# A new order of the steady heads' work on TensorE, ScalarE and VectorE

## The diff under test

The three lists of the twelve iterations 1 to 12 are written anew; the lists of iteration 0 have VT0 to VT3 at other places, and that of iteration 13 has its first two items swapped on TensorE. The items themselves are the same.

```diff
-            ORDER = ("SO P4 Z0 SQ Z1 K0 K1 OUT0 Z2 P5 Z3 K2 OUT1 OUT2 P6 P7 LA1 K3 LA2 OUT3 OUT4 LB1 OUT5 LB2 P0 OUT6 "
-                     "U1_0 U1_1 N21_0 N21_1 P1 U2_0 P2 P3 U2_1 VT0 OUT7 O0 VT1 O1 O2 O3 VT2 VT3").split()
-            ORDER_A = ("SQ SO P4 E0 Z0 E1 Z1 P5 E2 Z2 W SK S4 LA1 E3 P6 LA2 Z3 S5 LB1 P7 S6 LB2 U1_0 P0 U1_1 S7 P1 S0 P2 "
-                       "U2_0 U2_1 S1 P3 O0 VT0 O1 VT1 S2 O2 O3 VT2 S3 VT3").split()
-            ORDER_V = ("SO D0 D1 SQ P4 K0 D2 OUT0 K1 P5 OUT1 K2 D3 OUT2 K3 P6 OUT3 OUT4 OUT5 P7 OUT6 N21_0 P0 N21_1 P1 "
-                       "P2 OUT7 P3 O0 O1 O2 O3").split()
+            ORDER = ("P4 Z0 Z1 SO SQ K0 K1 OUT0 Z2 Z3 P5 K2 OUT1 K3 P6 P7 LA1 OUT2 LA2 OUT3 OUT4 LB1 OUT5 OUT6 LB2 P0 P1 "
+                     "U1_0 U1_1 N21_0 N21_1 P2 P3 U2_0 U2_1 VT0 VT1 OUT7 O0 VT2 O1 VT3 O2 O3").split()
+            ORDER_A = ("SQ P4 SO SK E0 Z0 Z1 E1 E2 Z2 Z3 W E3 P5 S4 P6 LA1 LA2 S5 P7 LB1 S6 LB2 P0 S7 P1 U1_0 U1_1 S0 P2 "
+                       "S1 P3 U2_0 U2_1 VT0 VT1 S2 O0 VT2 O1 VT3 S3 O2 O3").split()
+            ORDER_V = ("D0 D1 SO SQ P4 K0 D2 OUT0 K1 D3 K2 K3 OUT1 P5 OUT2 P6 OUT3 OUT4 P7 OUT5 OUT6 P0 N21_0 N21_1 P1 P2 "
+                       "P3 OUT7 O0 O1 O2 O3").split()
...
                 NG - 3: (
-                    ("SO Z0 P4 Z1 SQ Z2 K0 OUT0 K1 OUT1 Z3 K2 P5 K3 P6 OUT2 P7 LA1 OUT3 LA2 OUT4 LB1 OUT5 LB2 P0 OUT6 "
+                    ("Z0 SO P4 Z1 SQ Z2 K0 OUT0 K1 OUT1 Z3 K2 P5 K3 P6 OUT2 P7 LA1 OUT3 LA2 OUT4 LB1 OUT5 LB2 P0 OUT6 "
```

More of the change, by code:

```diff
@@ L864, in build @@
                     ("SQ K0 Z0 K1 Z1 LA1 K2 Z2 LA2 K3 Z3 LB1 P4 LB2 P5 U1_0 U1_1 P6 N21_0 N21_1 P7 U2_0 U2_1 P0 O0 P1 O1 "
-                     "VT0 P2 VT1 P3 O2 O3 VT2 VT3").split(),
-                    ("SQ Z0 Z1 LA1 Z2 LA2 Z3 LB1 W P4 LB2 P5 S4 U1_0 U1_1 SK P6 S5 U2_0 U2_1 P7 S6 P0 S7 O0 P1 S0 O1 VT0 "
-                     "P2 S1 VT1 P3 S2 O2 O3 VT2 S3 VT3").split(),
+                     "P2 VT0 P3 VT1 O2 VT2 VT3 O3").split(),
+                    ("SQ Z0 Z1 LA1 Z2 LA2 Z3 LB1 W P4 LB2 P5 S4 U1_0 U1_1 SK P6 S5 U2_0 U2_1 P7 S6 P0 S7 O0 P1 S0 O1 "
+                     "P2 S1 VT0 P3 S2 VT1 O2 VT2 S3 VT3 O3").split(),
                     ("SQ K0 K1 K2 K3 P4 MIX3 P5 N21_0 N21_1 P6 P7 P0 O0 P1 O1 P2 P3 O2 O3").split(),
```

## What the kernel has to compute

```python
mixed = silu(causal_conv1d(hidden @ w_qkv, conv_w))      # 4 taps
z = hidden @ w_z
q, k, v = split(mixed); q, k = l2norm(q), l2norm(k)
beta = sigmoid(hidden @ w_b)
g = -exp(A_log) * softplus(hidden @ w_a + dt_bias)
def step(St, inp):                                       # over 256 positions
    q_t, k_t, v_t, g_t, b_t = inp
    St = St * exp(g_t)
    v_old = einsum('bhk,bhkv->bhv', k_t, St)
    St = St + k_t[..., None] * ((v_t - v_old) * b_t[..., None])[:, :, None, :]
    return St, einsum('bhk,bhkv->bhv', q_t, St)
core = core * rsqrt(mean(core * core) + EPS) * norm_weight * silu(z)
x + core.reshape(B, S, VDIM) @ w_out + moe(layernorm(x))
```

## The kernel as it stood

| what | value |
|---|---|
| median of three runs | 1079.18 us |
| the profiled execution: its own time, its span | 1081.55 us, 1079.6 us |
| TensorE (PE) busy in the span | 1022.1 us, 95% |
| VectorE (DVE), ScalarE (ACT), GpSimd (POOL) busy | 805.1, 635.2, 522.7 us |
| one steady stretch, 617 to 668 us: PE, DVE, ACT busy of 51 | 49.70, 44.93, 35.95 us |
| ScalarE's square of keys and queries (L1188) starts in successive iterations | 566.30, 617.07, 668.27 us |

### One profiled run, no edit

One profiled execution on the slowest core, in us unless ns is written; L12 is line 12 of the kernel. 1 busy time (PEld: TensorE's weight loads), 2 busy tenths in 40 slices (PEclk: granted clock), 3 DMA queues, 4 the chain that ended last, 5 costly groups with the idle time before them and its releaser, 6 DMA issues.

```text
span 1079.6 us, 22259 instructions
## 1 busy us (share of the span) xinstructions
PE 1022.1 (95%) x8190; PEld 783.0 (73%) x8190; DVE 805.1 (75%) x1469; ACT 635.2 (59%) x1176; POOL 522.7 (48%) x1140
## 2 busy tenths in 40 slices
PE   4999999999999999999999999999999999997997
PEld 3765666677778787878686877777777778685876
DVE  4562422368699889898989898888888789888544
ACT  4441221235576768576777767676767576765642
POOL 4500000387373748374655647383838374755620
PEclk8999999999999999999999999999999899999989
DMA  9952111152405142333243333415151514233121
GB/s 323 398 168 92 45 35 64 58 172 45 118 21 118 51 115 64 102 76 128 38 128 48 119 57 109 103 62 126 41 126 51 115 57 109 66 100 53 28 44 49
DMA packets 183513, 103.16 MB, mean 96 GB/s; under 512 B 155632, under 2 KB 169584, under 8 KB 180080
## 3 DMA queue, kind: packets, MB, share of 16 engines
q1 hardware_dynamic: 181872, 97.55, 32.9%
q0 software_dynamic: 1536, 4.20, 1.1%
HBM read 79.77 MB, written 21.95 MB: 94 GB/s over the span
## 4 chain that ended last, share of the span: by engine, by line
PE 50%; DVE 16%; ACT 7%; issue 4%; POOL 2%; DMA 1%; SPq 0%; DVEq 0%; ACTq 0%
PE rg L1591 8%; DVE nm L1299 6%; PE rg L1558 5%; PE rg L1574 5%; DVE shared_down_or_conv L1262 5%; PE pj L1422 4%; PE pj L1424 4%; PE pj L1423 4%; PE rg L1566 3%; PE rg L1492 3%; ACT vn L1234 2%; PE rg L1575 2%; ACT sqk L1188 2%; DVE hidden_or_decays L1271 2%; PE rg L1537 2%
## 5 line engine op out<-in xcount | busy, mean ns | idle before, releaser
L1089 POOL TENSOR_TENSOR rows<-rows,shared_down_or_conv 128x126 f32<-128x126 f32 (+22 forms) x496 | 189.2, 382 | 225.2 <-DMA shared_down_or_conv<-n_scratch 187.4
L1262 DVE SCALAR_TENSOR_TENSOR shared_down_or_conv<-pj,taps,shared_down_or_conv 128x510 f32<-128x510 f32 x372 | 275.4, 744 | 26.7 <-ACT shared_down_or_conv L1140 17.6
L1092 POOL TENSOR_TENSOR rows<-rows 128x126 f32<-128x126 f32 (+22 forms) x496 | 196.1, 395 | 38.8
L1422 PE MATMUL pj<-xhi,whi 128*128 128x512 f32 x376 | 163.9, 436 | 1.0 <-DVE shared_down_or_conv L1262 1.0
L1299 DVE SCALAR_TENSOR_TENSOR nm<-rg,wneg,hidden_or_decays 128x512 f32<-128x512 f32 (+1 forms) x256 | 139.2, 608 | 14.5 <-PE rg L1494 14.3
L1424 PE MATMUL pj<-xhi,wlo 128*128 128x512 f32 x376 | 149.4, 397 | 0.0
L1423 PE MATMUL pj<-xlo,whi 128*128 128x512 f32 x376 | 149.0, 396 | 0.0
L1140 ACT ACTIVATE shared_down_or_conv<-pj,taps 128x512 f32<-128x512 f32 x124 | 85.2, 687 | 99.4 <-PE pj L1424 97.5
L1591 PE MATMUL rg<-wo,gated 128*128 128x256 f32 x512 | 133.3, 395 | 0.1
L1591 PEld LDWEIGHTS rg<-wo,gated 128*128 128x128 f32 x512 | 96.0, 195 | 15.6 <-issue 1.6
L1422 PEld LDWEIGHTS pj<-xhi,whi 128*128 128x128 f32 x376 | 71.0, 189 | 39.6 <-issue 21.8
(11 more groups left out here) (238 smaller groups left out, 1986.8 us busy)
## 6 DMA issues: line engine op xcount, KB each, us to landing
hidden_or_decays<-eg_scratch SPq DMA_DIRECT2D x16, 1536.0 KB, 8.7
wraw<-w_heads SPq DMA_DIRECT2D x16, 776.0 KB, 4.5
w1a<-w_up SPq DMA_DIRECT2D x9, 1024.0 KB, 10.7
shared_down_or_conv<-n_scratch SPq DMA_DIRECT2D x32, 256.0 KB, 4.0
w2a<-w_down SPq DMA_DIRECT2D x8, 512.0 KB, 12.7
wo<-w_out SPq DMA_DIRECT2D x16, 256.0 KB, 2.6
n_scratch<-nm SPq DMA_DIRECT2D x64, 64.0 KB, 2.0
rt_scratch<-shared_down_or_conv SPq DMA_DIRECT2D x32, 128.0 KB, 2.4
```

The source lines that it names most:

```text
L1089: gp.tensor_tensor(tmp, rb[:, 0:r, t:t + 1].to_broadcast([P, r, w]), nb[:, t:t + 1, t + 1:].to_broadcast([P, r, w]), ALU.mult).then_inc(el ...
L1092: gp.tensor_tensor(rb[:, 0:r, t + 1:], rb[:, 0:r, t + 1:], tmp, ALU.add).then_inc(elim, 1)
L1262: v.scalar_tensor_tensor(out=y, in0=it.pbank[item][:, :, 0:S - s], scalar=taps[par][:, piece(j)[0], KS - 1 - s:KS - s], in1=y, op0=ALU.mul ...
L1422: te.matmul(bank, whi[par][w], xhi[:, k, cols], start=(k == 0), stop=False)
```

## Measured

Run time went up by 3.8%.

The change made the kernel slower: 1120.45 us median (1118.44 to 1127.22, 10 runs) against 1079.32 us (10 runs); the ratio is 1.0384, 95% interval 1.0356 to 1.0412. A ratio leaves out an execution over 1.5% above the fastest of its kernel, which concerns only the one of 1117.55 us in the last experiment.

The account below looks back on a forecast made before the run. TensorE was taken to bound the steady iterations (49.70 of 51 us). Gains of 1.6 us less new waits left 0.8 us an iteration, times twelve 9.6 us: 1069.5 us, range 1060 to 1081.

Parts of the forecast that it names:

- the wait at LA2: TensorE at LA2: a new wait for OUT1's bank or for LA1's copy, 0.1 to 0.3 us an iteration lost.
- the wait at LA1: TensorE at LA1, 0.67 us behind the last piece: taken for the inverted blocks' DMA, to end with an earlier elimination.
- the three gains: TensorE's waits at SQ (about 0.45 us), SO (about 0.5 us) and LA1 (0.67 us) were to go, together 1.6 us an iteration.
- The waits of the key sums (SQ): TensorE at SQ, waiting for the square of keys and queries: about 0.45 us an iteration to be won.
- The third gain: TensorE at SO: with three pieces ahead, no more waiting for the square of O3, about 0.5 us an iteration won.
- The cost at Z2: TensorE at Z2: VectorE frees the bank of P4's convolution too late, 0.6 us an iteration lost.
- The net gain: Over the steady iterations: gains less new waits, 0.8 us an iteration, times twelve 9.6 us.
- The rival that the prediction named: VectorE's backlog holds banks at K3, LB2 and P0: 1.5 us more per iteration, 1088 us; chance of slower 0.12.

Follow-up runs that it names:

- the last experiment: Kernel before, with D3's scans moved between P5 and OUT1 in VectorE's list, into GpSimd's subtraction: 1110.76 us (1101.01 to 1117.55, 6 runs), ratio 1.0291.

## Looking back

### Why the prediction was wrong

I forecast 1069.5 us, faster, and held 1081 us for the upper end. The change took 1120.45 us.

The main cause: in each of the twelve steady iterations the new order lets VectorE start the scans of the last quarter of decays (D3) 0.05 us behind GpSimd's subtraction that makes the next weights' low parts, and the scans are held until that ends. They took 4.54 us instead of 1.26. With only ScalarE's rounding of the next weights, which the subtraction waits for, moved behind the scaling of those decays, and every item of VectorE and TensorE where the change put it, the kernel took 1061.01 us: the collision is worth 59.4 us. With only the scans moved away it took 1074.62 us, 15.2 us of a new wait included. With only the scans moved into the subtraction, the kernel before took 1110.76 us.

- The step that failed is the wait at LA2, the second join of the inverted blocks, which was put at 0.1 to 0.3 us, together with the wait at LA1, the first join, which was to end. TensorE waited 14.6 us at LA2 over the twelve iterations, 1.2 us each, and 16.1 us at LA1, 1.3 us each, against 3.6 us before. Both waits were for banks that VectorE had yet to empty. The sum counts VectorE's evacuations at their durations before (2.1 us for a key product) and has no term for an item that takes longer in its new place, because the new order of VectorE was never laid against GpSimd. The trace before had two signs. While the scans of D0 and D1 ran (616.93 to 619.86), a product of GpSimd on 128x110 took 0.65 us, and the one on 128x108 that began at 620.14 took 0.40 us. And the two scans that began at 885.19 took 2.16 us, beside a GpSimd copy that ran from 885.28 for 1.51 us.
- The delay had a second price, for which the prediction has no term. Behind the gap of 1.34 us before LA1, and in eleven of twelve iterations ahead of the gap before LA2, TensorE fell to half its clock for 6.8 us. With matmuls done twice ahead of both waits, which filled the first and left 0.67 us of the second, and the scans still held, the kernel was 22.5 us faster, 1097.91 us, at a mean clock of 0.995 against 0.960.
- Two of the three gains were real. The waits of the key sums (SQ) for the square of keys and queries went from 14 (5.6 us) to 3 (2.7 us). LA1's wait went when nothing collided. That the inverted blocks' DMA had ended it stays an inference: before, that transfer was issued by 633.2 and LA1 started at 635.82; after, it was issued by 656.5 and LA1 could have gone well before 664.6. The third gain was not there to be had: the prediction counts about 0.5 us an iteration for the sums of squares (SO) no longer waiting for the square of O3, but in the trace before they waited for it only twice, 1.4 us in all. One gain was not counted: 0.3 us ahead of LB2, the last of the four joins, in 14 iterations (4.5 us) became 0.6 us in all.
- The cost at Z2, which takes the bank of P4's convolution, was put at 0.6 us. In the trace after, the gap there is 0.17 to 0.26 us in eight iterations and 0.75 to 1.36 us in four, 0.45 us in the mean; in that of the 1061.01 us kernel the mean is 0.35 us.
- The net gain was put at 0.8 us an iteration; without the collision it is 18.4 us over twelve, 1.5 us each. So the reordering itself was forecast with the right sign and about half its size, and partly by luck, since one of its three gains was not there and another gain was. The waits that went at SQ, LA1 and LB2, less those that came at Z2, are about 8 us of the 18.4; what the rest is stays open.
- The rival that the prediction named, VectorE's backlog holding banks, would have needed the evacuations in a row to be too many. They are not: the 1061.01 us kernel has the same four key products ahead of LA1 and no wait for VectorE there. The waits looked like a backlog, and were one, but of 3.28 us of being held.

### What to carry to other kernels

When an order is changed on one engine, write down what the engines that share something with it do at the new moment. A duration read from the old trace holds only beside its old neighbours; here one step moved by one place on a third engine, ScalarE, decided between 1120 and 1061 us. Two steps on different engines that both follow from the same event keep their distance in every iteration, so a collision of that kind happens every time. An instruction whose mean changes between two traces at equal shape and count (746 to 1049 ns here) is the first thing to look for. And a wait of TensorE of 1.3 us can cost more than itself: look at the granted clock in the stretch behind it.

### What the runs showed of the hardware

- VectorE's TENSOR_TENSOR_SCAN, with two inputs in SBUF, is held while a GpSimd TENSOR_TENSOR reading SBUF is under way: 3.28 us lost when it started 0.05 us behind one of 3.46 us, about 2.1 us when 1.27 us behind one of 3.49 us. VectorE's SCALAR_TENSOR_TENSOR with one large input in PSUM is not: with the scans moved away, twelve of them took 6.38 us with the whole subtraction beside them, 0.53 us each, and eight took 4.26 us with nothing of it beside them, 0.53 us each as well.
- The other way round the scan slows GpSimd: a product on 128x96 took 0.63 us while scans ran (644.02 us in the trace after) and 0.37 us while none did (621.10 us in the trace before). The Trainium skill, in "SBUF — State Buffer", section "Who interferes with whom", says that a VectorE instruction with two SBUF inputs contends with a GpSimd instruction that reads SBUF, and that one with at most one such input, outside the modes that use two ports, does not. It also says that the order of issue decides who is blocked. The traces agree with that on all three counts, the scan included.
- TensorE's clock fell to 0.50 behind the gap of 1.34 us ahead of LA1, and behind one of 1.86 us ahead of K3 in the kernel before with the scans moved into the subtraction, and stayed there for 6.8 us in the iterations shown. In the kernel before it fell in one of the twelve iterations, at 843.2 us, behind a gap of 2.0 us ahead of LA1 (839.3 to 841.3 us). It did not fall behind a gap of 1.27 us ahead of OUT1 in each iteration, in the kernel with only the scans moved away (mean clock 0.997). Nor did it fall behind one gap of 1.42 us ahead of K3 (494.9 to 496.3 us, in the kernel before with the scans moved into the subtraction). So the length of one gap alone does not decide; what else does, for instance the 64 small matmuls of LA1 behind the 1.34 us gap, no run here separates. The Trainium skill, in "TensorE: Matmul & The Clock Gate", section "What's actually happening", says that the gate passes either half or all of the pulses; the rows show 0.50 and 1.00, and values between only in stretches in which it changed.
